# A fused recommender kernel: in the first unit, weight tiles and the second layer's evacuation are placed ahead of the next unit's table groups

## The diff under test

Only the first unit's order on ScalarE and VectorE changes. Weight tiles 20, 21 and 22 and the second layer's evacuation come before the next unit's first table group (with its numerical features), which now follows tiles 23 and 24. The next unit's second table group moves from ahead of the third layer's evacuation to behind the fourth layer's: on VectorE ahead of the logit's addition, on ScalarE behind the casts of the next unit's weight tiles 1 to 3. Other units keep their order.

```diff
--- before.py
+++ after.py
@@ -406,18 +406,22 @@
                 split_w(u, 2 * Q + 1)
                 act.wait_ge(wide_added, ADDS * (u + 1))
                 fold(u, n, 2 * u, wide[P // 2:, 0:n])
-                for kt in range(2 * Q + 2, ST2 - 1):
+                turn = STREAM - 2 if u == 0 else ST2 - 1
+                for kt in range(2 * Q + 2, turn):
                     split_w(u, kt)
-                if n_next:
+                if n_next and u > 0:
                     start_unit(u + 1, n_next)
-                for kt in range(ST2 - 1, STREAM - 2):
+                for kt in range(turn, STREAM - 2):
                     split_w(u, kt)
                 evacuate(u, n, 1)
                 for kt in range(STREAM - 2, STREAM):
                     split_w(u, kt)
+                if u == 0:
+                    start_unit(1, n_next)
                 if n_next:
                     split_w(u + 1, 0)
-                    split_x(u + 1, n_next, 1)
+                    if u > 0:
+                        split_x(u + 1, n_next, 1)
                 if not n_next:
                     relu_wide(u, n)
                     act.wait_ge(wide_relu, u + 1)
@@ -430,6 +434,8 @@
                     fold(u, n, 2 * u + 1, h_f[P // 2:, 0, 0:n])
                     for kt in range(1, WS):
                         split_w(u + 1, kt)
+                    if u == 0:
+                        split_x(1, n_next, 1)
                     act.wait_ge(logits_read, u + 1)
                     sums = logit[:, 0:n]
                 else:
@@ -617,18 +623,16 @@
                     split_w(2 * Q + 1)
                 fold(n, 2 * u, wide[0:P // 2, 0:n], wide_split)
                 if first:
-                    for kt in range(2 * Q + 2, ST2 - 1):
+                    for kt in range(2 * Q + 2, STREAM - 2):
                         split_w(kt)
-                if n_next:
+                elif n_next:
                     start_unit(u + 1, n_next)
-                if first:
-                    for kt in range(ST2 - 1, STREAM - 2):
-                        split_w(kt)
                 evacuate(u, n, 1)
                 if first:
                     for kt in range(STREAM - 2, STREAM):
                         split_w(kt)
-                if n_next:
+                    start_unit(1, n_next)
+                elif n_next:
                     split_x(u + 1, n_next, 1)
                 if not n_next:
                     dve.wait_ge(linear_hi, 1)
@@ -636,6 +640,8 @@
                 evacuate(u, n, 2)
                 if n_next:
                     evacuate(u, n, 3)
+                    if first:
+                        split_x(1, n_next, 1)
                     dve.wait_ge(wide_relu, u + 1)
                     dve.wait_ge(logits_done, u + 1)
                     nc.vector.tensor_tensor(logit[:, 0:n], home(u, LOGIT)[0:1, 0:n], relu_w[:, 0:n], ALU.add).then_inc(logits_read, 1)
```

## What the kernel has to compute

```python
emb = emb_tables[table_ids, cat_features]                    # 26 x 2048 rows of 64, fp32
emb_flat = jnp.transpose(emb, (1, 0, 2)).reshape(2048, 26 * 64)
x = jnp.concatenate([numerical_features, emb_flat], axis=1)  # 2048 x 1677
linear_out = jax.nn.relu(x @ w_wide + b_wide)
h = x
for w, b in ((w0, b0), (w1, b1), (w2, b2), (w3, b3)):        # 1677 -> 1024 -> 1024 -> 512 -> 256
    h = jax.nn.relu(h @ w + b)
dnn_out = h @ w4 + b4                                        # 256 -> 1
return jax.nn.sigmoid(dnn_out + linear_out)
```

## Baseline

| engine | busy us | share of the span |
|---|---|---|
| TensorE matmul | 593.3 | 94% |
| TensorE weight load | 528.3 | 83% |
| GpSimd | 403.2 | 64% |
| VectorE | 264.0 | 42% |
| ScalarE | 260.2 | 41% |

### Its profile

The page is one execution under the profiler, slowest core; times in us unless marked ns, Lnnn a source line. Parts: engine busy times, 40 slices in busy tenths (PEclk is TensorE's granted clock), DMA queues, the critical chain, the costliest instruction groups (busy, mean ns, idle before and its releaser), DMA issues.

```text
span 634.2 us, 8824 instructions
## 1 busy us (share of the span) xinstructions
PE 593.3 (94%) x3175; PEld 528.3 (83%) x3175; DVE 264.0 (42%) x616; ACT 260.2 (41%) x404; POOL 403.2 (64%) x423
## 2 busy tenths in 40 slices
PE   0098998999999999999999999999999999999998
PEld 0097998999999999899998888888888888888885
DVE  6547769544335442253155342342344344030223
ACT  5256546534536432172335232352435333151323
POOL 6777777777777777777777777777777774000000
PEclk9999999999999999999999999999999999999999
DMA  7749599899999588777775677767675676555500
GB/s 246 267 144 350 163 402 342 319 319 338 350 309 325 181 271 245 232 243 248 251 226 158 209 224 209 234 216 220 219 210 158 191 211 227 188 192 191 196 34 0
DMA packets 83141, 146.81 MB, mean 232 GB/s; under 512 B 14677, under 2 KB 15464, under 8 KB 83098
## 3 DMA queue, kind: packets, MB, share of 16 engines
q1 hardware_dynamic: 69632, 132.56, 61.3%
q0 software_dynamic: 13312, 13.66, 10.0%
q10 hardware_dynamic: 154, 0.04, 0.0%
HBM read 133.08 MB, written 13.12 MB: 231 GB/s over the span
## 4 chain that ended last, share of the span: by engine, by line
PE 58%; POOL 30%; issue 9%; DMA 2%; DVE 0%; ACT 0%; DVEq 0%
POOL rows L299 30%; PE bank L684 14%; PE bank L683 14%; PE bank L682 14%; PE bank L732 8%; PE bank L723 4%; DMA rows<-emb,idx 2%; PE bank L699 1%; PE bank L700 1%; PE bank L705 1%; PE bank L743 1%; DMA par<-params 0%; PE bank L703 0%; PE bank L786 0%; DVE turned L519 0%
## 5 line engine op out<-in xcount | busy, mean ns | idle before, releaser
L299 POOL DMA_INDIRECT rows<-emb,idx x416 | 401.6, 965 | 128.2 <-issue 125.9
L313 ACT CAST w_h<-w_in 128x1024 fp32r<-128x1024 f32 x125 | 129.4, 1049 | 184.2 <-DMA w_in<-w 86.6
L682 PE MATMUL bank<-even_h,w_h 128*128 128x512 f32 (+3 forms) x310 | 108.0, 348 | 1.9 <-DVE w_l L488 1.8
L683 PE MATMUL bank<-even_l,w_h 128*128 128x512 f32 (+3 forms) x310 | 107.6, 347 | 0.0
L684 PE MATMUL bank<-even_h,w_l 128*128 128x512 f32 (+3 forms) x310 | 107.6, 347 | 0.0
L682 PE MATMUL bank<-x_h,w_h 128*128 128x512 f32 (+3 forms) x280 | 97.7, 349 | 0.1
L683 PE MATMUL bank<-x_l,w_h 128*128 128x512 f32 (+3 forms) x280 | 97.5, 348 | 0.0
L684 PE MATMUL bank<-x_h,w_l 128*128 128x512 f32 (+3 forms) x280 | 97.4, 348 | 0.0
L732 PE MATMUL bank<-x_h,w_h 128*128 128x512 f32 (+3 forms) x240 | 83.2, 351 | 4.4 <-ACT x_h L330 4.4
L732 PE MATMUL bank<-x_h,w_l 128*128 128x512 f32 (+3 forms) x240 | 82.8, 349 | 0.0
L523 DVE TENSOR_TENSOR x_l<-turned,x_h 128x256 fp32r<-128x256 f32 (+3 forms) x120 | 37.4, 370 | 89.9 <-ACT x_h L330 88.2
(11 more groups left out here) (90 smaller groups left out, 722.6 us busy)
## 6 DMA issues: line engine op xcount, KB each, us to landing
w_l<-lo_kept SPq DMA_DIRECT2D x200, 256.0 KB, 3.4
w_in<-w0e SPq DMA_DIRECT2D x130, 256.0 KB, 5.1
w_in<-w SPq DMA_DIRECT2D x120, 256.0 KB, 4.5
lo_kept<-w_l SPq DMA_DIRECT2D x25, 512.0 KB, 6.9
rows<-emb,idx POOLq DMA_INDIRECT x416, 4.1
h_f<-w SPq DMA_DIRECT2D x1, 512.0 KB, 6.0
h_f<-w0n SPq DMA_DIRECT2D x1, 320.0 KB, 3.6
num_in<-num_t SPq DMA_DIRECT2D x2, 96.0 KB, 3.9
```

What stands on the lines that cost most here:

```text
L299: pool.indirect_dma_start(rows[q][:, c, :], None, emb, bass.IndirectOffsetOnAxis(ap=idx[:, at:at + 1], axis=0)).then_inc(rows_here[q], 16)
L313: nc.scalar.copy(w_h[:, s, :], w_in[:, s, :]).then_inc(w_hi, 1)
L682: nc.tensor.matmul(dst, wh[:, cols], xh, start=False, stop=False, skip_group_check=shared)
L683: nc.tensor.matmul(dst, wh[:, cols], xl, start=False, stop=False, skip_group_check=shared)
```

## Forecast, written ahead of the run

The prediction took TensorE to bound the kernel: 637.26 us before, plus 2.3 us of standing for the logit, minus 0.2 us of gain, gave about 639.4 us, with a range of 637.6 to 641.2 us.

## Measured

The kernel needs nearly the same time, 0.27% more.

The changed kernel took 638.77 us (median of 21 runs, 636.90 to 641.86), the kernel before 637.30 us (median of 21, 635.79 to 639.11). The ratio is 1.0027, with a 95% interval of 1.0016 to 1.0037: slower by some 1.7 us (0.0027 x 637.30). The profiled execution of the changed kernel took 641.86 us, the longest of its 21, and had a span of 640.1 us against 634.2 us before, so the two profiles stand further apart than the two medians do.

The account below looks back on a forecast made before the run.

Parts of the forecast that it names:

- The wait for the logit: At the next unit's late output tiles: TensorE arrives at 124.95 us, logit read at 127.27 us, a 2.3 us stall.
- The wait for weight tile 20: First unit, second layer: TensorE's 1.79 us wait for this tile's low part vanishes, but little of it reaches the end.
- 0.1 to 0.3 us of gain from the first group's move: Ahead of the third layer: TensorE comes 1.8 us sooner but waits there instead, keeping only this much.
- the sum: Whole kernel: 637.26 + 2.3 - 0.2, about 639.4 us.
- The strongest other side: Second layer's evacuation starts earlier as tile 22 comes sooner, logit's stall is shorter: about 635.3 us; chance of faster 0.10.

## Looking back

### Why the prediction was right, and what it missed

**The main cause.** The kernel became slower because VectorE's addition of the first unit's logit was put behind the next unit's second table group. TensorE needs that addition before it may write the bank of the next unit's late output tiles, and it stood still for 2.02 us, until 127.91 us. With the addition alone put back ahead of the group, the wait was gone and the time was that of the kernel before within the noise (637.57 us, ratio 1.0003, 0.9987 to 1.0018, where the whole change has 1.0027, 1.0016 to 1.0037). With that second move alone, in the kernel before, the time was 640.42 us (ratio 1.0036, 1.0017 to 1.0055). The starts of the units in the eight profiles separate the two moves: the start of the second unit shows what the first unit lost or won, and the second unit's own time has the logit's wait in it.

| kernel | second unit starts, us | wait for the logit, us | second unit's time, us |
|---|---|---|---|
| before, two profiles | 118.27, 118.66 | none | 93.72, 93.62 |
| changed, two profiles | 119.06, 119.94 | 2.02, 2.03 | 97.43, 95.95 |
| changed, addition put back ahead | 118.78 | none | 93.62 |
| changed, second group back ahead of the third layer's evacuation | 121.58 | none | 93.61 |
| before, with the second group moved | 118.43 | 2.04 | 97.45 |
| changed, fewer bytes stored | 114.90 | 2.03 | 97.45 |

Without the wait the second unit takes 93.6 to 93.7 us in every profile; with it 2.3 us more at the full clock, and 3.8 us more where half the clock follows. The starts differ by 0.4 and 0.9 us between two profiles of one kernel, so only the two far ones (114.90 and 121.58 us) say something by themselves.

**The wait for the logit.** The prediction added up ScalarE's three weight casts, the group's casts and low parts, its wide additions and the logit, and had the addition ended at 127.27 us; it ended at 127.45 + 0.41 = 127.86 us, 0.6 us later. It took TensorE to arrive at 124.95 us, as before, and so to wait 2.3 us. But the whole second unit stood 0.8 us later in this profile (119.06 against 118.27 us), TensorE with it, and the wait was 2.02 us. What it cost was 2.3 us of the unit's time at the full clock, as forecast. The mechanism and, in the profiled executions, the size were right; that both ends of the wait came later than forecast, and by nearly the same amount, was luck.

**The wait for weight tile 20.** The prediction said that it vanishes and that little comes of it, because the second layer's evacuation stands behind tile 22, which comes late on a busy DMA. That held. In the first profile the 1.79 us turned into 1.42 + 0.53 = 1.95 us of waits one layer on, and VectorE's first ReLU stayed where it was, 101.80 us against 101.83. With fewer bytes stored in that stretch, and the changed order untouched, the tile's cast came 3.9 us earlier, both waits fell away, and the time was 637.41 us with the logit's wait still in it. That the DMA's load sets when tile 22 comes is shown by this; how much of the gain the kernel before would have had from fewer bytes is not, as that wasn't run.

**The step that failed: 0.1 to 0.3 us of gain from the first group's move.** None showed. The second unit's first tiles started at 119.06 and 119.94 us in two profiles of the changed kernel, at 118.27 and 118.66 us in two of the kernel before. In the first of them the clock has a part in it: the granted clock fell to half from about 104.1 to 107.3 us, behind the two new waits. There 15 matmuls of 256 columns started 0.215 us apart where 0.12 us is usual, 15 x 0.095 = 1.4 us, part of which an older wait of 0.44 us took up. All three profiles with a wait of 1.4 to 1.7 us and one of 0.5 us in that place have this stretch (the changed kernel in its first profile, and it with the logit's addition put back or with the second group ahead of the evacuation); the second profile of the changed kernel and the one with fewer bytes stored lack the long wait and the stretch. In that second profile the clock fell earlier, at 70 to 74 us, and tile 22 came 1.6 us later. The time without the logit's wait, 1.0003 of the kernel before (0.9987 to 1.0018), leaves room for an effect of this move between 0.8 us of gain and 1.1 us of loss, so how much it costs or brings on average stays open.

**What was not in the sum at all: the clock behind the logit's wait.** Three of four profiles with this wait show about 3.4 us at half the clock behind it. From the late tiles to the third weight tile it took 3.68 us in the first profile of the changed kernel against 2.05 us before, 1.6 us more, and 2.15 us in the second, where the clock stayed full. The clock explains only a part of the spread of the times. Of the changed kernel's 21 runs (636.90 to 641.86 us) the seven with a granted clock of 1.000 over the span have a median of 638.02 us, the ten with 0.997 one of 639.1 us, and the four with 0.995 one of 641.2 us; the seven alone still spread over 2.1 us. The kernel before has runs at 0.997 too, and both its profiles have a stretch at half the clock near 60 to 65 us. Of 29 other runs of the kernel before, measured beside the variants, the eight at 1.000 have a median of 636.84 us. That is about 1.2 us less than the changed kernel's at the same clock, where the traces have 2.3 us for the wait. Both profiles of the changed kernel are of long executions (641.86 and 641.29 us), and where the shorter ones save the rest was not profiled. So the forecast of 639.4 us came within 0.6 us of the median of 638.77 us in part by luck: it left out a clock that adds in some executions, and the typical execution lost less than the 2.3 us that it put down for the wait.

**The strongest other side** was that tile 22 comes sooner once the tiles ahead of it are handled in time. It did not: in the changed kernel its transfer began at 90.84 us and the cast followed at 99.38 us; in the second profile of the kernel before they are at 91.05 and 99.74 us. It took fewer bytes on the DMA to bring it sooner.

### What to carry to other kernels

Before work is moved behind a later stage on one engine, look for the small instruction already there that another engine waits for. Here an addition of 0.41 us, kept ahead of the group, took the ratio from 1.0027 to 1.0003. When a wait is taken away, find what the next consumer waits for last: if that is a transfer on a full DMA, the wait may only move, as it did here (1.79 us ahead of one layer, 1.95 us ahead of the next). And price a new gap of TensorE of about 2 us as the gap and, in some executions, about 1.5 us of lower clock behind it.

### What the runs showed of the hardware

- After a gap of about 2 us the granted clock was at half for some 3.4 us in some executions and stayed full in others, with the same kernel and a gap of the same length (2.02 us, then 0.59 at 128 to 132 us; 2.03 us, then 1.00). A shorter gap could bring it and a longer one not: it fell behind waits of 1.42 and 0.53 us close together (0.57 at 104 to 108 us), and stayed full behind one of 2.68 us in the kernel before with the second group moved (1.00 from 68 to 76 us). These are the two levels 1.2 and 2.4 GHz; 128x320 matmuls started 0.267 us apart at the lower and 0.147 us at the upper one.
- The Trainium skill, "TensorE: Matmul & The Clock Gate", Part 1, states that the gate's ratio K was seen at 4 and 8 of 8 only, and that matmuls back to back start exactly their column count divided by 1.2 GHz apart while the array is cold: by estimate 266.7 ns for 320 columns. By that rule the trace agrees (0.267 us). For the full clock the same part gives columns by 2.4 GHz plus about 2.5 ns, by estimate 135.8 ns for 320 columns; here 147 ns was measured, each matmul with a weight load of its own, and the measurement decides.
- A busy share doesn't show a lower clock. In a stretch of 4.00 us TensorE is 4.00 us busy at a granted clock of 0.57 and of 1.00; the count of matmuls (24 and 36) does.
- One unit's tempo can differ between executions at the full granted clock. The 128x448 matmuls of the third unit started 0.203 us apart in one profile of the kernel before and 0.207 us in its other one and in the other six, up to 1.36 us over the unit. The cause is open.
